# Inverse roots of the head norms and of the layer norm variance as powers on GpSimd

### What does this kernel compute?

```python
xn = _layernorm(x, axis=-1)                    # x: (16, 512, 128), eps 1e-5
x = x + attn(xn) + ffn(xn)

# attn: per head of 16 channels, for q, k and v
norm = jnp.sqrt(jnp.sum(x * x, axis=-1, keepdims=True))
normed = x / jnp.maximum(norm, 1e-12)
state = normed * jnp.exp(1j * phases)          # then three entangling layers for q and k,
...                                            # patterns over the heads, softmax of four circuits,
amps = jnp.sqrt(probs + 1e-12)                 # amplitudes, weighted values, output projection

# ffn: top 2 of 8 experts per token, 128 -> 512 -> 128
h = jax.nn.gelu(x_flat @ W1[e] + b1[e], approximate=False)
```

### What does the change do?

The root on ScalarE, the reciprocal on VectorE and (for the layer norm) the product with the mean become a `pow` by -0.5, and a product, on GpSimd. VectorE adds one small operation that scales the variance and adds eps. GpSimd computes a block's inverse norms after its indirect DMAs: after the third part of the scatter in other steps, after the fourth in routed ones; both lie behind `gather` of the next block in the usual case. The square roots of `amplitude` stay on ScalarE.

```diff
-            def norm_sqrt(k):
-                act.wait_ge(ss_step.sem, ss_step.value(k))
-                if k >= 1:
-                    act.wait_ge(rnorm_made.sem, rnorm_made.value(k - 1))
-                act.activation(norm[:], ss[:, 1, :], ACT.Sqrt).then_inc(norm_ready.sem, 1)
...
-                if exists(far) and far >= 1:
-                    norm_sqrt(far)
...
+            def inverse_sd(k):
+                pool.wait_ge(ln_step.sem, ln_step.value(k - FIRST))
+                if k >= FIRST + 1:
+                    pool.wait_ge(xn_ready.sem, xn_ready.value(k - 1))
+                pool.tensor_tensor(rstd[:], moments[:, 2], minus_half[:].to_broadcast([P, T]), ALU.pow).then_inc(rstd_step.sem, 1)
+                pool.wait_ge(rstd_step.sem, rstd_step.value(k - FIRST, 1))
+                pool.tensor_tensor(moments[:, 3], moments[:, 0], rstd[:], ALU.mult).then_inc(rstd_step.sem, 1)
+
+            def inverse_norms(k):
+                pool.wait_ge(ss_ready.sem, ss_ready.value(k))
+                if k >= 1:
+                    pool.wait_ge(a0_ready.sem, a0_ready.value(k - 1))
+                    pool.wait_ge(v_ready.sem, v_ready.value(k - 1))
+                pool.tensor_tensor(rnorm[:], ss[:, 1], minus_half[:].to_broadcast([P, T * 3 * NH]), ALU.pow).then_inc(rnorm_made.sem, 1)
...
+                if exists(j) and j >= 5:
+                    inverse_sd(j)
                 scatter_part(k, 0)
                 scatter_part(k, 1)
                 if len(combined) < 2:
                     for b in coming:
                         gather(b)
                 scatter_part(k, 2)
+                if routed_group(k) is None and exists(far) and far >= 1:
+                    inverse_norms(far)
                 scatter_part(k, 3)
+                if routed_group(k) is not None and exists(far) and far >= 1:
+                    inverse_norms(far)
...
             def normalise(k):
-                dve.wait_ge(norm_ready.sem, norm_ready.value(k))
-                if k >= 1:
-                    dve.wait_ge(v_ready.sem, v_ready.value(k - 1))
-                dve.reciprocal(rnorm[:], norm[:]).then_inc(rnorm_made.sem, 1)
                 dve.wait_ge(rnorm_made.sem, rnorm_made.value(k))
```

More of the change, by code:

```diff
@@ L193, in build @@
         sup_tmp = sb("sup_tmp", [P, 8])
-        eps_ln = sb("eps_ln", [P, 1])
         eps_amp = sb("eps_amp", [P, 1])
-        tiny = sb("tiny", [P, 1])
         rank = sb("rank", [P, E])
@@ L200, in build @@
         moments = sb("moments", [P, 4, T])
-        sd = sb("sd", [P, T])
         stats0 = sb("stats0", [P, FIRST * T, 6])
         moments0 = sb("moments0", [P, 4, FIRST * T])
-        sd0 = sb("sd0", [P, FIRST * T])
         rstd0 = sb("rstd0", [P, FIRST * T])
@@ L210, in build @@
         ss = sb("ss", [P, 2, T * 3 * NH])
-        norm = sb("norm", [P, T * 3 * NH])
+        minus_half = sb("minus_half", [P, 1])
         rnorm = sb("rnorm", [P, T * 3 * NH])
@@ L317, in build @@
         first_var = sem("first_var")
-        first_sd = sem("first_sd")
+        first_rstd = sem("first_rstd")
         first_moments = sem("first_moments")
@@ L326, in build @@
         scattered = [sem(f"scattered_{g}") for g in range(NG)]
-        ln_step = signal("ln_step", T + 8)
-        sd_ready = signal("sd_ready")
+        ln_step = signal("ln_step", T + 7)
+        rstd_step = signal("rstd_step", 2)
         xn_ready = signal("xn_ready", T)
@@ L337, in build @@
         sq_ready = signal("sq_ready", T)
-        ss_step = signal("ss_step", 2)
-        norm_ready = signal("norm_ready")
+        ss_summed = signal("ss_summed")
+        ss_ready = signal("ss_ready")
         rnorm_made = signal("rnorm_made")
@@ L932, in angle_tables @@
                 act.activation(sup_tmp[:, 4:8], sup_tmp[:, 0:4], ACT.Exp).then_inc(const_act, 1)
[L934 to L937, removed]
             def first_layer_norm(k):
@@ L944, in first_layer_norm @@
                                    bias=moments0[:, 3, at:at + 1], scale=rstd0[:, at:at + 1]).then_inc(xn_ready.sem, 1)
[L946 to L950, removed]
             def layer_norm(k):
-                act.wait_ge(ln_step.sem, ln_step.value(k - FIRST))
+                act.wait_ge(rstd_step.sem, rstd_step.value(k - FIRST))
                 for t in range(T):
@@ L970, in copy_proj @@
                     act.wait_ge(a0_ready.sem, a0_ready.value(o))
-                    act.wait_ge(ss_step.sem, ss_step.value(o))
+                    act.wait_ge(ss_ready.sem, ss_ready.value(o))
                 for t in at:
@@ L1128, in copy_mT @@
                 act.activation(measT[:], ps_t[:], ACT.Copy).then_inc(mT_ready.sem, 1)
-            first_ln_sd()
             for j in range(2):
@@ L1138, in _ @@
                 copy_xT(j)
-                if j == 2:
-                    norm_sqrt(0)
                 if j == 3:
@@ L1191, in _ @@
                     amplitude(k)
-                if exists(j) and j >= 5:
-                    ln_sd(j)
                 if exists(far) and far >= 1:
@@ L1241, in _, with first_inverse_sd @@
                                pattern=[[1, P]], channel_multiplier=-1).then_inc(ones_made, 1)
+            def first_inverse_sd():
+                pool.wait_ge(first_var, 1)
+                pool.tensor_tensor(rstd0[:], moments0[:, 2], minus_half[:].to_broadcast([P, FIRST * T]), ALU.pow).then_inc(first_rstd, 1)
+                pool.wait_ge(first_rstd, 1)
+                pool.tensor_tensor(moments0[:, 3], moments0[:, 0], rstd0[:], ALU.mult).then_inc(first_moments, 1)
+            def inverse_sd(k):
[11 more added lines that the diff above has]
+                pool.tensor_tensor(rnorm[:], ss[:, 1], minus_half[:].to_broadcast([P, T * 3 * NH]), ALU.pow).then_inc(rnorm_made.sem, 1)
             done = [0]
@@ L1253, in _ @@
                 split(pool.memset(pick[row:row + 1, :], 1.0))
+            first_inverse_sd()
             pool.wait_ge(bias_in, 80)
@@ L1336, in scatter_part @@
                         scatter(g, range(*SCATTERED[g][at]))
+            inverse_norms(0)
             for k in STEPS:
-                n, far = k + 1, k + 2
+                n, j, far = k + 1, ln_block(k), k + 2
                 combined = combined_at.get(k, [])
@@ L1383, in const @@
                     dve.wait_ge(named, 1)
-            const(dve.memset(eps_ln[:], 1e-5))
             const(dve.memset(eps_amp[:], 1e-12))
-            const(dve.memset(tiny[:], 1e-30))
+            const(dve.memset(minus_half[:], -0.5))
             for j in range(E):
@@ L1508, in first_norms @@
                 const(dve.tensor_scalar(moments0[:, 0], moments0[:, 0], -0.5, None, ALU.mult))
[L1509 to L1512, removed]
+                const(dve.tensor_tensor(moments0[:, 2], moments0[:, 1], moments0[:, 2], ALU.add))
+                const(dve.tensor_scalar(moments0[:, 2], moments0[:, 2], 1.0 / C, 1e-5, ALU.mult, ALU.add), first_var)
             def layer_norm_stats(k):
@@ L1516, in layer_norm_stats @@
                 if k >= FIRST + 1:
-                    dve.wait_ge(xn_ready.sem, xn_ready.value(k - 1))
+                    dve.wait_ge(rstd_step.sem, rstd_step.value(k - FIRST - 1))
                 for t in range(T):
@@ L1530, in layer_norm_stats @@
                 tt(moments[:, 2], moments[:, 1], moments[:, 2], ALU.add, ln_step)
[L1532 to L1536, removed]
+                dve.wait_ge(ln_step.sem, ln_step.value(k - FIRST, T + 6))
+                dve.tensor_scalar(moments[:, 2], moments[:, 2], 1.0 / C, 1e-5, ALU.mult, ALU.add).then_inc(ln_step.sem, 1)
             def keep_scores(k):
@@ L1545, in norm_squares @@
                 dve.wait_ge(sq_ready.sem, sq_ready.value(k))
[L1546 to L1549, removed]
+                if k >= 1:
+                    dve.wait_ge(rnorm_made.sem, rnorm_made.value(k - 1))
+                dve.tensor_reduce(ss[:, 0], sq.rearrange("p t (g d) -> p (t g) d", d=HD), AX_X,
+                                  ALU.add).then_inc(ss_summed.sem, 1)
+                dve.wait_ge(ss_summed.sem, ss_summed.value(k))
+                dve.tensor_scalar(ss[:, 1], ss[:, 0], 1e-24, None, ALU.max).then_inc(ss_ready.sem, 1)
             def normalise(k):
-                dve.wait_ge(norm_ready.sem, norm_ready.value(k))
-                if k >= 1:
-                    dve.wait_ge(v_ready.sem, v_ready.value(k - 1))
-                dve.reciprocal(rnorm[:], norm[:]).then_inc(rnorm_made.sem, 1)
                 dve.wait_ge(rnorm_made.sem, rnorm_made.value(k))
@@ L1818, in _ @@
                     grown_twice(n)
-                if exists(j) and j >= 5:
-                    invert_sd(j)
                 if exists(k):
```

### Where does the old version spend its time?

The page is one execution under the profiler, slowest core; times in us unless marked ns, Lnnn a source line. Parts: engine busy times, 40 slices in busy tenths (PEclk is TensorE's granted clock), DMA queues, the critical chain, the costliest instruction groups (busy, mean ns, idle before and its releaser), DMA issues.

```text
span 1188.3 us, 28233 instructions
## 1 busy us (share of the span) xinstructions
PE 807.9 (68%) x10145; PEld 674.7 (57%) x10145; DVE 708.7 (60%) x1278; ACT 738.5 (62%) x1586; POOL 472.4 (40%) x437
## 2 busy tenths in 40 slices
PE   3432378877974888877855888787758787877241
PEld 2221367766863776666654767676657666666231
DVE  5664066667864485867762485788547575757040
ACT  3333278756874787967663796877558776786131
POOL 4017421202744363405755240624764333731364
PEclk9955578987997788987976898788869898899555
DMA  8317338483768449593953959494945976495613
GB/s 255 130 29 140 76 83 137 101 139 66 169 129 154 76 124 142 148 115 90 175 106 93 134 154 117 95 151 102 180 99 142 121 158 100 129 134 135 94 36 71
DMA packets 300712, 143.32 MB, mean 121 GB/s; under 512 B 151651, under 2 KB 278307, under 8 KB 300067
## 3 DMA queue, kind: packets, MB, share of 16 engines
q1 hardware_dynamic: 273699, 80.68, 42.6%
q0 software_dynamic: 12544, 31.48, 10.1%
q10 hardware_dynamic: 14336, 29.37, 8.9%
HBM read 65.28 MB, written 57.28 MB: 103 GB/s over the span
## 4 chain that ended last, share of the span: by engine, by line
ACT 19%; PE 18%; DMA 16%; POOL 12%; issue 12%; DVE 12%; SPq 9%; ACTq 2%; DVEq 1%; POOLq 0%
DMA x_tile<-rows_in 6%; POOL rows_in L1302 6%; PE ps_h L659 4%; DVE xy L1495 4%; PE ps_f L674 4%; ACT hid L1093 4%; POOL got L1318 3%; PE ps_a L749 3%; SPq L522 3%; SPq L521 3%; DMA states<-sqy 3%; DMA k_rows<-states 2%; DMA xy<-xy 2%; ACT L1093 2%; DVE xy L1675 2%
## 5 line engine op out<-in xcount | busy, mean ns | idle before, releaser
L1265 POOL TENSOR_TENSOR sqx<-sqx,sqy 128x512 f32<-128x512 f32 x64 | 101.7, 1613 | 537.7 <-ACT sqy L1005 388.7
L659 PE MATMUL ps_h<-turned,w_up 128*128 128x128 f32 x1248 | 197.0, 307 | 86.7 <-ACT turned L1086 73.3
L659 PEld LDWEIGHTS ps_h<-turned,w_up 128*128 128x128 f32 x1248 | 171.6, 212 | 119.8 <-ACT turned L1086 96.6
L1093 ACT ACTIVATE hid<-ps_h,w_up 128x128 f32<-128x128 f32 x624 | 181.4, 384 | 70.8 <-PE ps_h L659 41.3
L674 PE MATMUL ps_f<-w_res,hid 128*128 x1248 | 198.0, 310 | 13.2 <-issue 6.9
L674 PEld LDWEIGHTS ps_f<-w_res,hid 128*128 128x128 f32 x1248 | 179.5, 221 | 21.6 <-issue 20.3
L1318 POOL DMA_INDIRECT got<-rows_out,row_of x112 | 120.1, 1072 | 84.5 <-DMA rows_out<-turned 49.6
L1302 POOL DMA_INDIRECT rows_in<-xn,row_of x128 | 132.6, 1036 | 39.0 <-issue 38.1
L1086 ACT ACTIVATE turned<-ps_f 128x256 f32<-128x256 f32 (+1 forms) x164 | 66.0, 403 | 127.3 <-PE ps_f L651 70.7
L651 PE MATMUL ps_f<-ident,x_tile 128*128 128x128 f32 x156 | 48.7, 312 | 114.7 <-DMA x_tile<-rows_in 112.9
L1744 DVE COPY w_up<-w_res 128x516 f32 x156 | 73.0, 485 | 71.4 <-ACT hid L1093 44.8
(11 more groups left out here) (250 smaller groups left out, 1527.6 us busy)
## 6 DMA issues: line engine op xcount, KB each, us to landing
states<-xy ACTq DMA_DIRECT2D x32, 512.0 KB
k_rows<-states SPq DMA_DIRECT2D x128, 128.0 KB
x_tile<-rows_in SPq DMA_DIRECT2D x156, 64.0 KB, 2.4
rows_out<-turned SPq DMA_DIRECT2D x156, 64.0 KB
q_rows<-states SPq DMA_DIRECT2D x128, 64.0 KB
sqy<-sqx POOLq DMA_DIRECT2D x16, 448.0 KB, 4.5
sqy<-sqx POOLq DMA_DIRECT2D x16, 384.0 KB
rows_in<-v_rows SPq DMA_DIRECT2D x2, 2496.0 KB, 10.2
```

What stands on the lines that cost most here:

```text
L659: last = nc.tensor.matmul(ps_h[:, c, :], w_up[:, n % WS, c * P:(c + 1) * P], turned[:, x_turn(n) % FS, 0, :], start=True, stop=True)
L1093: act.activation(hid[:, n % 2, c, :], ps_h[:, c, :], ACT.Gelu, bias=w_up[:, n % WS, HID + c:HID + c + 1]).then_inc(hidden_ready.sem, 1)
L1265: pool.tensor_tensor(out_, a, b, op).then_inc(sig.sem, 1)
```

### How fast was the old version?

| | |
|---|---|
| median of 3 runs | 1192.8 us |
| span of the profiled execution | 1188.3 us |
| TensorE matmul busy | 807.9 us (68%) |
| ScalarE busy | 738.5 us (62%) |
| VectorE busy | 708.7 us (60%) |
| GpSimd busy | 472.4 us (40%) |
| `norm_sqrt`, ScalarE root | 16 of 283 ns each |
| VectorE reciprocal of the norms | 16 of 746 ns each |
| `ln_sd`, ScalarE root | 11 of 295 ns each |
| GpSimd `v_tok` product, 128x512 | 16 of 1242 ns each |
| chain that ended last | ACT 19%, PE 18%, DMA 16%, POOL 12%, issue 12%, DVE 12%, SPq 9% |

### Did it help?

Run time went up by 16.0%.

The changed kernel takes 1382.3 us (median of 4 runs, 1382.1 to 1385.1), against 1193.6 us beside it: a ratio of 1.160, with a 95% interval of 1.157 to 1.164. It is 189 us slower. The forecast was 1200 us, at most 1224.

The account below looks back on a forecast made before the run. The prediction held that no engine bounds the kernel over the whole span, each step being a chain through ScalarE, TensorE, VectorE, GpSimd and DMAs. It summed 1192.8 - 16 + 23 = 1200 us, range 1170 to 1224.

Parts of the forecast that it names:

- the forecast's two terms: Over the whole kernel: 16 us saved on ScalarE, and 23 us lost to GpSimd's order, added to 1192.8 us.
- the place in GpSimd's order: In three routed steps inverse norms come behind all scatters: about 8, 8 and 10 us later, 23 us kept.
- With an estimated 2 us for the power: On GpSimd behind the routed steps' scatters: each power of the inverse norms takes 2 us, which no row prices.
- The price of a slower power: On GpSimd: if the power took 8 us instead of 2, the kernel would be slower still, near 1225 us.
- ScalarE's gain: At step ends, root and two table loads go: about 2 us in 8 of 13 unrouted steps, 16 us.
- The part that argued that only some of it is on the path: Of 43 us of ScalarE work removed in 15 steps, not all shortens the path, as VectorE's last copies wait for Gelus.
- The layer norm was rightly called small: On ScalarE: the layer norm's root shares amplitude's table, so only the root's 0.3 us goes, no table load.
- The rival way: Entangling's delay hides behind the tiles' wait for scattered rows, every unrouted step keeps 2.5 us: about 1161 us; no own chance.

### Why was the prediction wrong?

The main cause is the duration of the power on GpSimd. Over 128x96 floats it takes 15.66 us, the prediction put an estimated 2 us, and it lies in a gap that was 4 to 5 us long, between the sums of squares and the product by which the next block's entangling starts. With a product of constants in its place, 0.35 us long, the kernel took 1213.1 us where the change takes 1382.3: 169 of the 189 us lost. TensorE's clock, which no run isolates, does not go with the time: the granted clock over the span was 0.82 in the profiled execution of the kernel before and 0.81 in that of the changed kernel, whose other three took as long (1382 us) at 0.77 to 0.78. TensorE's matmuls were busy 34 us longer all the same (841.9 us after, 807.9 before), and how much of that reached the time stays open.

- The whole sum, from the runs, for comparison with the forecast's two terms, -16 us for ScalarE without the root and its table loads, and +23 us for the place in GpSimd's order:

| what is changed | us | time it leads to |
|---|---|---|
| kernel before, beside the experiments | | 1192.9 |
| layer norm's inverse root on GpSimd | +2.0 | 1194.9 |
| heads' root and its table loads off ScalarE (root left out) | -23.3 | 1171.6 |
| inverse norms made on GpSimd behind its DMAs, by a product of 0.35 us | +41.5 | 1213.1 |
| power over the first 48 columns | +61.3 | 1274.4 |
| power over the other 48 | +107.9 | 1382.3 |

- **"With an estimated 2 us for the power"** is the step that failed, and all else is small beside it: the term was 2 us, and the power took 15.66 us. It took the cost of a power from GpSimd's product (1.24 us for 512 columns then), though no row priced a power. The runs show three widths on one line: 20 columns 3.56 us, 48 columns 8.03 us, 96 columns 15.66 us, so 12.1 us for 76 columns more, or 0.16 us a column. The product of 512 columns takes 1.07 us, 0.002 us a column. The Trainium skill, "GPSIMD Engine Reference", in its opening calls GpSimd the wrong choice for ordinary elementwise arithmetic, VectorE being "roughly 2× faster". The direction agrees with this case, but for the power the trace has another size: 15.66 us against 1.03 us for ScalarE's root and VectorE's reciprocal together.
- **The price of a slower power was written down and sized too low.** The prediction gave 1225 us for a power of 8 us. With 8.03 us over half the columns the kernel took 1274.4 us. The 6 us above the estimate were counted as about 25 us over the whole kernel, but nearly every step waits for the inverse norms: with the power over 48 columns 15 of VectorE's 16 products that need them start within 0.4 us of its end, and with the power over all 96 columns the product starts within 0.2 us of its end in every step. Of the second half's 7.6 us each, 122 us in all, 107.9 us reached the end. The first half's added 61.3 us, since VectorE had 3 to 4.5 us of other work before the product anyway.
- **ScalarE's gain was right in kind, too small in size.** It was put at 2 us in 8 of the steps, 16 us. Without the root (left out altogether, so this is the most that the move could bring) it was 23.3 us, of 44 us of ScalarE's work taken away: 31 table loads and 16 roots. The part that argued that only some of it is on the path held. The Trainium skill, "ScalarE: Activation LUTs", section "What ACT_TABLE_LOAD costs", gives 1283 ns for a load, and about 1380 ns of drain with it. The trace agrees on the load, 1283 ns in each of the root's 15 loads before the change; a drain is not seen in it, as these 15 loads have 0.3 us of idle time before them in all.
- **GpSimd's order costs, and more than forecast.** Behind the scatters of the routed steps (2, 6 and 10, in which a group's rows are sent to their experts) 8, 8 and 10 us were expected and 23 kept "after what later waits absorb". With a product of 0.35 us there, the place costs 41.5 us; by the lengths of the steps 6, 11 and 20 us stay in the routed ones. Step 10 was sized at half of what it is: the next entangling starts 31 us later, since the scatters of this step (all 32 of the group), eight gathers and then the product stand in one queue, and the next step gives only 11 us back. One delay was not foreseen at all, behind the first group's scatters before step 0. It is 27 us long and costs nothing, as TensorE, and ScalarE and VectorE behind it, wait 32 us for the first scattered rows in that stretch anyway.
- **The layer norm was rightly called small:** moved alone it costs 2 us.
- **The rival way, that the delay hides behind the tiles' own wait for rows,** holds in full for that first delay only; of the three in the routed steps 1, 8 and 11 us are given back in the step behind. The range of 1170 to 1224 us left no room for a power that no row had priced.

### What carries over to other kernels?

An operation that no row prices must not be priced by its neighbours on the same engine, as a power here by a product: time it alone at two widths first, or let the range cover tens of times its neighbours' price. Then multiply by the steps if it lies between a step's last result and the next step's first use, where the slack is what the present way takes (here 4 to 5 us). Taking ScalarE's table switches away is worth having (at most 23 us of 1193 here, with the root left out), but what replaces the root must be short, and must not queue behind indirect DMAs of 1.3 us each.

### What did the runs show of the hardware?

GpSimd's power by tensor goes with the columns at 0.16 us each over 128 partitions (20, 48 and 96 columns in 3.56, 8.03 and 15.66 us), while its product of 96 columns takes 0.35 us: a factor of 44 for the same shape. The three widths lie on one line with a fixed part of 0.4 us, an estimate from these figures, which gives 1.0 us for four columns. Of the eleven powers of four columns in the changed kernel the shortest took 1.04 us, and the others 1.4 to 1.9 us (1.5 in the mean); what adds the 0.4 to 0.9 us there stays open. The 16 powers of 96 columns lie between 15.63 and 15.74 us, whatever the other engines were doing.
